# Rounding copies of the projections moved to the head of each step in two attention layers

## The edit

Outlets move to the head of a step: on ScalarE always; on VectorE ahead of the row maximum in even steps and right after it in odd steps (where the scores are there already), ahead of the reciprocal and of the low half of z. The row maximum becomes a function. The diff for the first layer; the second is changed in the same way, with its own test of which outlets ScalarE and VectorE take:

```diff
--- before.py
+++ after.py
@@ -479,6 +479,9 @@
 
                 def body(b):
                     for s in range(STEPS):
+                        for slot, m, off in outlets:
+                            if slot == s and b.on(off) and m not in ("V", "O", "Y"):
+                                outlet(b, m, off)
                         exists, r = step(b, s - 3)
                         if exists:
                             z, place = r // HPT, r % HPT
@@ -495,9 +498,6 @@
 
                                 act.wait_ge(full["O"], b.at(off)(1, 0))
                             nc.scalar.copy(zT[0][:, z, :], ps_z[:, 0:S]).then_inc(z_hi_done, 1)
-                        for slot, m, off in outlets:
-                            if slot == s and b.on(off) and m not in ("V", "O", "Y"):
-                                outlet(b, m, off)
                         if b.on(0):
                             act.wait_ge(max_done, b.at()(2 * STEPS, 2 * s + 2))
 
@@ -604,18 +604,28 @@
                         nc.vector.tensor_tensor(absmax, absmax, tile_max[:], ALU.max).then_inc(absmax_step, 1)
                         dve.wait_ge(absmax_step, at(2, 2))
 
+                def maximum(b, s):
+                    if not b.on(0):
+                        return
+                    dve.wait_ge(scores_full, b.at()(STEPS, s + 1))
+
+                    dve.wait_ge(exp_done, b.at()(2 * STEPS, 2 * (s - MB + 1)))
+                    carry_wait()
+                    for qt in range(TT):
+                        nc.vector.tensor_tensor_reduce(
+                            out=scores_masked[:, s % MB, qt, :], in0=ps_scores[s % SC][:, qt, :], in1=minus_mask[:, qt, :],
+                            scale=1.0, scalar=-LOWEST, op0=ALU.add, op1=ALU.min,
+                            accum_out=minus_max[:, s % SB, qt:qt + 1]).then_inc(max_done, 1)
+
                 def body(b):
                     for s in range(STEPS):
-                        if b.on(0):
-                            dve.wait_ge(scores_full, b.at()(STEPS, s + 1))
-
-                            dve.wait_ge(exp_done, b.at()(2 * STEPS, 2 * (s - MB + 1)))
-                            carry_wait()
-                            for qt in range(TT):
-                                nc.vector.tensor_tensor_reduce(
-                                    out=scores_masked[:, s % MB, qt, :], in0=ps_scores[s % SC][:, qt, :], in1=minus_mask[:, qt, :],
-                                    scale=1.0, scalar=-LOWEST, op0=ALU.add, op1=ALU.min,
-                                    accum_out=minus_max[:, s % SB, qt:qt + 1]).then_inc(max_done, 1)
+                        if s % 2:
+                            maximum(b, s)
+                        for slot, m, off in outlets:
+                            if slot == s and b.on(off) and m not in ("O", "Y"):
+                                outlet(b, m, off)
+                        if s % 2 == 0:
+                            maximum(b, s)
                         exists, r = step(b, s - 1)
                         if exists:
                             dve.wait_ge(exp_done, b.at()(2 * STEPS, 2 * (s - 1) + 2))
@@ -628,9 +638,6 @@
                             dve.wait_ge(z_hi_done, b.at(off)(ZT, z + 1))
                             nc.vector.tensor_tensor(zT[1][:, z, :], ps_z[:, 0:S], raw(zT[0][:, z, :]),
                                                     ALU.subtract).then_inc(z_done, 1)
-                        for slot, m, off in outlets:
-                            if slot == s and b.on(off) and m not in ("O", "Y"):
-                                outlet(b, m, off)
                         background(b, s)
 
                 run_unrolled(body, -2, 2)
...
```

More of the change, by code:

```diff
@@ L942, in body @@
                     for s in range(STEPS):
+                        for slot, m, off in outlets:
+                            if slot == s and b.on(off) and m[0] not in "VO":
+                                outlet(b, m, off)
                         exists, r = step(b, s - 3)
@@ L958, in body @@
                             nc.scalar.copy(zT[0][:, b.par(off), 2 * zp:2 * zp + 2, :], ps_z[:, :, :]).then_inc(z_hi_done, 1)
-                        for slot, m, off in outlets:
-                            if slot == s and b.on(off) and m[0] not in "VO":
-                                outlet(b, m, off)
                         if b.on(0):
@@ L1037, in background, with maximum @@
                         dve.wait_ge(absmax_step, at(2, 2))
+                def maximum(b, s):
+                    if not b.on(0):
+                        return
+                    dve.wait_ge(scores_full, b.at()(STEPS, s + 1))
+                    dve.wait_ge(exp_done, b.at()(2 * STEPS, 2 * (s - SB + 1)))
+                    nc.vector.tensor_reduce(minus_max[:, s % SB, :], ps_scores[s % SC][:, :, :], axis=AX.X,
+                                            op=ALU.max, negate=True).then_inc(minus_max_done, 1)
                 def body(b):
                     for s in range(STEPS):
[L1041 to L1046, removed]
+                        if s % 2:
+                            maximum(b, s)
+                        for slot, m, off in outlets:
+                            if slot == s and b.on(off) and m != "O":
+                                outlet(b, m, off)
+                        if s % 2 == 0:
+                            maximum(b, s)
                         exists, r = step(b, s - 1)
@@ L1059, in body @@
                                                     ALU.subtract).then_inc(z_done, 1)
-                        for slot, m, off in outlets:
-                            if slot == s and b.on(off) and m != "O":
-                                outlet(b, m, off)
                         background(b, s)
```

## What the kernel has to compute

```python
x = x + jnp.tanh(g_xattn[0]) * _L0_xattn_ref(_layernorm(x), ctx, ctx, ...)   # 16 heads of 16
x = x + jnp.tanh(g_ffn[0]) * _L0_ffn_ref(_layernorm(x), ...)
x = x + jnp.tanh(g_xattn[1]) * _L1_xattn_ref(_layernorm(x), ctx, ctx, ...)   # 16 heads of 64
x = x + jnp.tanh(g_ffn[1]) * _L1_ffn_ref(_layernorm(x), ...)

# _L0_xattn_ref
score = jnp.einsum('bhqd,bhkd->bhqk', qh, kh) / scale + mask
attn = jax.nn.softmax(score, axis=-1)
z = jnp.einsum('bhqk,bhkd->bhqd', attn, vh).transpose(0, 2, 1, 3).reshape(B, S, D) @ Wd
x = layernorm(z, g1, be1) + q
ff = jax.nn.relu(x @ W1 + b1) @ W2 + b2
return layernorm(ff + x, g2, be2)

# _L1_xattn_ref: q, k, v projected to 16 heads of 64, softmax without a mask, out @ Wo
```

## The kernel as it stood

| what | value |
|---|---|
| time of the profiled execution | 4356.22 us |
| its span | 4354.4 us |
| TensorE busy over the span | 3684.7 us (85%) |
| VectorE, ScalarE, GpSimd busy | 2748.0, 2568.7, 1484.7 us |
| first attention layer, copy of transposed probabilities on ScalarE (line 489) | 576 ns each |
| second layer, the same (line 950) | 588 ns each |
| ScalarE rounding copy of q, first layer (line 468) | 592 ns each |
| VectorE remainder of a hidden tile, first layer (line 546) | 687 ns each |
| VectorE row maximum, second layer (line 1045) | 683 ns each |
| VectorE reciprocal, first layer (line 624) | 161 ns each |
| VectorE normalisation of the output, first layer, 128x256 (line 530) | 1207 ns each |

### Its profile

How to read it: one execution, slowest core, us unless ns; L and a number is a source line. 1 busy time by engine, 2 the same in 40 slices (tenths; PEclk the granted TensorE clock), 3 DMA queues, 4 the chain that set the end, 5 groups by cost and what they waited for, 6 DMA issues and landing times. The chain is left out here.

```text
span 4354.4 us, 89341 instructions
## 1 busy us (share of the span) xinstructions
PE 3684.7 (85%) x30924; PEld 3116.6 (72%) x30924; DVE 2748.0 (63%) x7058; ACT 2568.7 (59%) x6648; POOL 1484.7 (34%) x1622
## 2 busy tenths in 40 slices
PE   5888888888888873665999999999999985977988
PEld 4777777777777762234888877888878774977978
DVE  4666667666676655784555555555555555679854
ACT  4666666666666642553666666666666661477765
POOL 3555555555555550001333333333333330000000
PEclk8999999999999986897999999999999997989999
DMA  2010001000010001141000100001000103432333
GB/s 67 16 35 26 25 26 32 31 26 26 25 38 25 21 20 59 43 148 68 25 26 28 35 26 26 26 31 32 26 26 25 33 16 121 158 103 87 120 99 97
DMA packets 178704, 209.23 MB, mean 48 GB/s; under 512 B 13153, under 2 KB 151137, under 8 KB 178274
## 3 DMA queue, kind: packets, MB, share of 16 engines
q1 hardware_dynamic: 178274, 203.68, 14.5%
HBM read 133.37 MB, written 70.25 MB: 47 GB/s over the span
## 5 line engine op out<-in xcount | busy, mean ns | idle before, releaser
L1082 POOL TENSOR_TENSOR a_probs<-a_exps,a_inv_sums 128x512 f32<-128x512 f32 x512 | 533.4, 1042 | 840.0 <-DVE a_inv_sums L1052 815.2
L654 POOL TENSOR_TENSOR a_probs<-a_exps,a_inv_sums 128x512 f32<-128x512 f32 x512 | 535.1, 1045 | 515.7 <-DVE a_inv_sums L624 514.0
L506 ACT ACTIVATE a_exps<-a_scores_masked,a_minus_max 128x256 f32<-128x256 f32 x1024 | 513.5, 506 | 268.8 <-DVE a_minus_max L615 268.8
L950 ACT COPY a_pT<-a_ps_pT 128x512 f32<-128x512 f32 x512 | 301.0, 588 | 498.5 <-PE a_ps_pT L908 471.0
L967 ACT ACTIVATE a_exps<-a_ps_scores,a_minus_max 128x256 f32<-128x256 f32 x1024 | 482.8, 484 | 71.9 <-DVE a_minus_max L1045 71.9
L615 DVE CUSTOM_DVE_ANT_0 a_scores_masked<-a_ps_scores,a_minus_mask 128x256 f32<-128x256 f32 x1024 | 392.2, 421 | 166.3 <-PE a_ps_scores L406 133.7
L489 ACT COPY a_pT<-a_ps_pT 128x512 f32<-128x512 f32 x512 | 295.0, 576 | 320.5 <-PE a_ps_pT L441 320.4
L1045 DVE TENSOR_REDUCE a_minus_max<-a_ps_scores 128x2 f32<-128x512 f32 x512 | 349.4, 683 | 133.5 <-PE a_ps_scores L873 131.1
L441 PE MATMUL a_ps_pT<-c_ident,a_probs 128*128 128x128 f32 x2048 | 341.0, 291 | 85.9 <-POOL a_probs L654 44.4
L441 PEld LDWEIGHTS a_ps_pT<-c_ident,a_probs 128*128 128x128 f32 x2048 | 232.0, 146 | 169.2 <-POOL a_probs L654 84.3
L908 PE MATMUL a_ps_pT<-c_ident,a_probs 128*128 128x128 f32 x2048 | 323.0, 280 | 19.7 <-ACT a_pT L950 19.6
(11 more groups left out here) (328 smaller groups left out, 12474.9 us busy)
## 6 DMA issues: line engine op xcount, KB each, us to landing
a_ctx<-in_ctx SPq DMA_DIRECT2D x64, 256.0 KB, 3.3
x<-a_x_new SPq DMA_DIRECT2D x64, 256.0 KB, 2.1
xn<-a_xn_new SPq DMA_DIRECT2D x64, 256.0 KB, 2.2
f1u_xT_hi<-xT_dram SPq DMA_DIRECT2D x64, 256.0 KB, 2.6
f1u_xT_lo<-xT_dram SPq DMA_DIRECT2D x64, 256.0 KB, 2.9
a_x<-in_x SPq DMA_DIRECT2D x32, 256.0 KB, 3.8
a_x_res<-in_x SPq DMA_DIRECT2D x32, 256.0 KB, 3.0
f0u_xn<-xn SPq DMA_DIRECT2D x16, 512.0 KB, 3.7
```

The source lines that it names most:

```text
L506: nc.scalar.activation(exps[:, s % EB, qt, :], scores_masked[:, s % MB, qt, :], ACT.Exp, bias=minus_max[:, s % SB, qt:qt + 1], scale=-1.0, ...
L654: nc.gpsimd.tensor_tensor(probs[:, r % PB], exps[:, r % EB], inv_sums[:, r % SB, :].unsqueeze(2).broadcast_to([P, TT, S]), ALU.mult).then_ ...
L950: nc.scalar.copy(pT[:, z % ZB, :, j, :], ps_pT[:].rearrange("p k q c -> p k (q c)")).then_inc(pT_done, 1)
L1082: nc.gpsimd.tensor_tensor(probs[:, r % PB], exps[:, r % EB], inv_sums[:, r % SB, :].unsqueeze(2).broadcast_to([P, TT, S]), ALU.mult).then_ ...
```

## Measured

Faster: a run takes 1.5% less time than it did.

The changed kernel takes 4288.22 us (median of four runs, 4286.61 to 4297.95) against 4357.71 before; the ratio is 0.9849, 95% interval 0.9829 to 0.9869, so it is 1.5% faster. The profiled execution of after took 4297.95 us, the longest of its four, so the two traces differ by 58.2 us of span and not by the 69.5 us of the medians.

What follows compares the result with a forecast made beforehand. TensorE was taken to bound both attention layers. Of its waits 78 us could go and about 30 us come back, leaving 48 us off 4357.71: 4,311 us, range 4,255 to 4,360.

Steps and rivals of the forecast that it cites:

- TensorE's waits for remainders: Both layers: 35 us for x5T and second-product hidden tiles, 38 for xT and kT, 5 for reciprocal; 78 could go.
- The term for k: Second layer: TensorE's wait for the remainder of kT, 9.0 us per 24 elements, counted among waits that could go.
- The largest wait: First layer, remainder of step 15: 47.8 us per 22 elements should mostly stay; only 5 us over 32 goes.
- What comes back: Copy of transposed probabilities, now behind a rounding copy of about 0.6 us, makes TensorE wait: about 30 us taken off.
- the reading of TensorE's waits from its matmuls alone: Both attention layers: only TensorE's own waits can give time back, at most 47 us per 24 elements in the second.
- The row maximum held back in even steps would starve the exponentials: Even steps: maximum behind the remainder makes transposes wait, 0.1 us in 1,024 steps, 102 us; about 4,383 us; slower 0.12.

Runs made afterwards that it cites:

- ScalarE's half alone: Kernel before, with only ScalarE's rounding copies moved to the head of the step and VectorE in its old order: 4315.24 us, ratio 0.9908.
- VectorE's half alone: Kernel before, with only VectorE's remainders moved to the head of the step (row maximum behind them in even steps), ScalarE's order unchanged: 4441.54 us, ratio 1.0196.

## Review

### Why the prediction was right, and where its sum was off

The forecast was 4,311 us, 48 us faster, with 4,255 to 4,360 as its range; measured were 4288.22 us, 69 us faster.

**The main cause.** The gain comes from two re-orderings that belong together: ScalarE rounds a projection before it waits for the transposed probabilities and for z, and VectorE takes the remainder before the low half of z. A kernel with just these two, the row maximum and the reciprocal left in their old places, took 4287.55 us, ratio 0.9848, against 4288.22 and 0.9849 for the whole change and 4354.97 beside it before. ScalarE's half alone took 4315.24 us, VectorE's half alone 4441.54. In the first layer ScalarE's half is enough: where TensorE's granted clock is 0.96, two batch elements took 95.3 us with it, 95.6 with the whole change and 97.3 before. (The whole layer, from the first to the last new x, went from 1,485.0 to 1,442.5 us with it, but the clock over the layer was higher too, 0.96 against 0.95; at the same clock some 31 of the 42.5 us are left.) In the second it wins nothing alone (1,509.1 against 1,501.7), because VectorE takes the low half of z first, and that one's rounded half now comes later; with the remainder ahead of it the layer takes 1,482.6. The rest of the change is worth little: the times of the two kernels are the same. In the traces the whole change has a second layer that is 6.5 us shorter (1,476.1, at a clock of 1.00 in both) and a first layer that is 13.1 us longer (1,459.8 against 1,446.7). Of the latter only some 3 us remain where the clock is the same 0.96 (95.6 against 95.4 us for two elements); the rest isn't explained, and the traced execution of the whole change was the slowest of its four.

**TensorE's waits for remainders are what goes.** Right. The sum said that 78 us of such waits could go. Between the first and the last new x of each layer they fell from 18.2 to 1.6 us for x5T, from 18.0 to 2.4 for the hidden tiles at the second product, from 23.1 to nothing for xT and from 11.2 to nothing for k; with 6.4 us at step 15, that makes 72.9 us. The term for k needs the remainder ahead of the row maximum in even steps: with just the two re-orderings its 11.2 us stay (of the weight loads' 36.6 us half, 18.3), and the time is the same.

**The largest wait stays.** Right: the wait for the hidden remainder of step 15 went from 66.9 to 60.5 us, where 5 us had been allowed for.

**What comes back was taken as 30 us, behind the copy of transposed probabilities.** Too small, and only partly that copy. TensorE's visible waits grew by 54.8 us: in the second layer 13.5 us for the copy of transposed probabilities (17.0 to 30.5), as forecast, and 17.0 us for the low half of z, which had changed places with the remainder of xT; in the first layer 0.8 us for that copy and 23.5 us for the probabilities. The last was not foreseen: the reciprocal, which GpSimd's probabilities need, stood behind a remainder that waited for ScalarE. With the reciprocal put ahead of it in odd steps that wait fell from 65.2 to 27.9 us and the first layer by 14.4 us, and the kernel took 4276.99 us, 11 less than with the whole change.

**The wins were also too small, and that is why the total came out larger than forecast.** The step that failed is the reading of TensorE's waits from its matmuls alone, with the idle time between matmuls as all that could come back. Visible idle time fell by 21.8 us in the two layers (224.2 to 210.2 and 58.4 to 50.6), yet they became 50.8 us shorter: 29 us came off TensorE's "busy" time with the same 12,134 matmuls in the second layer (1,443.35 to 1,425.47 us) at a granted clock of 1.00 in both. The weight loads show nearly all of it: their own busy time changed by only 0.9 us in the first layer (1,083.16 to 1,082.29) and 2.1 in the second (1,192.75 to 1,190.63), so 24.3 and 23.5 us of the layers' 25.2 and 25.6 came off the time in which no weights were loaded. Before the change they waited 90 times for the remainder of k, 36.6 us, where matmuls showed 30 waits of 11.2 us in all; after it they waited once, 0.3 us. The term for k was sized at about 12 us over 32 elements; read from the weight loads it is 38 (36.6 x 32/31). That the forecast still came within 23 us of the measured time is luck in part: too little was counted as won and too little as coming back, and the two errors offset each other. The Trainium skill, page "Perfetto Trace Analysis", section "Identifying the Most-Contended Engine", says that the busy share of matmuls is no good measure of how near TensorE is to its limit; the trace agrees, here because time held up is counted in: the second layer's 12,134 matmuls count 17.9 us less when they are held up less.

**The row maximum held back in even steps would starve the exponentials.** Half of it happened and cost nothing. ScalarE's wait for the maximum rose from 68.1 to 174.3 us in the second layer, and with the maximum first in every step it was 76.2 us, yet the second layer took 1,478.6 us against 1,476.1 and the kernel 4300.37, no faster than the 4288.22 of the whole change. It did cost time where the rounded half comes late: with VectorE's half alone that wait was 286.5 us in the second layer, and the kernel lost 87 us. That both engines' queues keep their program order is what makes such pairs of lists matter; the Trainium skill, page "PSUM — Partial Sum Buffer", section "Engine vs sequencer instructions", calls these queues strict FIFO, and the timelines of the second layer's step 5 agree: with ScalarE's half alone the remainder of xT started at 2525.62 us, 1.6 us after its high half was done (2523.42 + 0.59 = 2524.01), behind a low half of z that was itself waiting.

**What stays open.** The 7.4 us of the profiled difference outside the two stretches, and the few microseconds that the order in even steps may be worth, were not taken apart. Nor was it tried why the granted clock in the first layer differs between the kernels (0.93 to 0.96), so a difference of some ten microseconds between their first layers need not be the order's.

### What to carry to other kernels

When one engine's output is picked up by a second engine, re-order both queues by the same rule, and check each consumer's list for an entry that now comes later and stands in front of the one you made earlier: half of such a change can win nothing (second layer, +7.4 us) or lose 2%. Size TensorE's waits from the rows of its weight loads as well as from its matmuls, since a stall that ends before the modelled end of the matmul ahead of it is counted as busy. Compare stretches of two kernels at the same granted clock. And look for what is pushed back: a 0.16 us reciprocal behind a remainder that waits took back some 11 us.

### What the runs showed of the hardware that was not expected

The same instruction, the new x of the first layer on VectorE, took a median of 1,414 ns with the whole change, and 1,104 ns with the reciprocal ahead of the remainder in odd steps. In the second layer, where one input comes from PSUM, it took 743 ns. The first layer's has two inputs in SBUF, and its end follows GpSimd's product; in the last two elements, where no such product ran beside it, it took 0.75 us as well. With the whole change (timeline of one element):

```profile
498.92 1.04 POOL L661 TENSOR_TENSOR a_probs<-a_exps,a_inv_sums 128x512 f32<-128x512 f32 x1
...
499.10 1.42 DVE L592 SCALAR_TENSOR_TENSOR a_x_new<-a_y,c_gates,a_x_res 128x512 f32<-128x512 f32 x1 [0.68 <-POOL a_y L681]
```

With the reciprocal first:

```profile
489.78 1.05 POOL L664 TENSOR_TENSOR a_probs<-a_exps,a_inv_sums 128x512 f32<-128x512 f32 x1
...
490.27 1.11 DVE L592 SCALAR_TENSOR_TENSOR a_x_new<-a_y,c_gates,a_x_res 128x512 f32<-128x512 f32 x1
```

GpSimd's product ends at 499.96 and at 490.83 us; the new x ends at 500.52 and 491.38, 0.56 and 0.55 us later, though it began 0.18 us after the product in one and 0.49 us in the other. The Trainium skill, page "SBUF — State Buffer", section "Who interferes with whom", says that a VectorE instruction with two SBUF inputs contends with a GpSimd instruction that reads SBUF; these rows agree. It is a price on VectorE ahead of step 15, where TensorE's largest wait of the first layer stands; that it lengthens that wait wasn't tried.
